# The order of tokens in a stored row of taps, and of positions in a value patch, in a deformable-convolution stage

### What does this kernel compute?

```python
def _dcn_core(v, offset, mask):           # bilinear sampling at 9 shifted points for each token and group
    ...
    acc = corner(y0, x0, wy0 * wx0)
    acc = acc + corner(y0, x1, wy0 * wx1)
    acc = acc + corner(y1, x0, wy1 * wx0)
    acc = acc + corner(y1, x1, wy1 * wx1)
    ...
    out = jnp.einsum('nglpc,nglp->nglc', acc, m)
...
x = x + _L0_conv_ref(_ln_c(x), ...)        # values, offsets and masks, _dcn_core, output projection
t = t + _L0_ffn_ref(_ln_t(t), ...)         # top-1 of 8 experts, 256 -> 1024 -> 256
```

### What does the change do?

A row of 64 tokens was stored in its natural order: block, then place in block. Now it is stored as place (8), then block (8). The two instructions that split the turned taps out of PSUM (ScalarE's copy and VectorE's subtraction) read PSUM and write in the new order. So the selection matmul, which took every eighth token of a row as its moving operand (bf16, 16 bytes apart), now takes eight neighbouring ones; it still holds four groups and all rows of blocks of the strip, so the number of matmuls and of weight loads is unchanged. The pixels of a patch are now counted row by row (y, then x) rather than column by column, in the selection matrix and in V. V is loaded by one DMA for each block (120 partitions, 1 KB each) where it was one for each patch row of a row of blocks (12 partitions 10 apart, 8 x 1 KB each).

```diff
+        def in_rows(ap):
+            return ap.rearrange("p h (y b x) -> p (h y) x b", b=W // BW, x=BW)
+
+        def by_place(ap):
+            return ap.rearrange("p h (y x b) -> p (h y) x b", b=W // BW, x=BW)
...
-                    nc.scalar.activation(KB[:, c % 2, 0], psK[:], ACT.Copy).then_inc(ks_high, 1)
+                    nc.scalar.activation(by_place(KB[:, c % 2, 0]), in_rows(psK[:]), ACT.Copy).then_inc(ks_high, 1)
...
-                    nc.vector.tensor_tensor(KS[:], psK[:], KB[:, c % 2, 0], ALU.subtract).then_inc(rest, 1)
+                    nc.vector.tensor_tensor(by_place(KS[:]), in_rows(psK[:]), by_place(KB[:, c % 2, 0]), ALU.subtract) \
+                        .then_inc(rest, 1)
...
-        V_IMG = [16 * RH * sum(len(strips[s]) for s in range(k, NS, 2)) for k in range(2)]
+        V_IMG = [16 * NBX * sum(len(strips[s]) for s in range(k, NS, 2)) for k in range(2)]
...
-                    for r in range(RH):
-                        corner = v_pad[n, BH * by + r, 0, 0:1]
-                        src = bass.AP(corner.tensor, corner.offset, [[C, RW], [BW * C, NBX], [1, C]])
-                        sp.dma_start(V[r:r + RH * (RW - 1) + 1:RH, s % 2, NBX * i:NBX * (i + 1)], src) \
+                    for bx in range(NBX):
+                        corner = v_pad[n, BH * by, BW * bx, 0:1]
+                        src = bass.AP(corner.tensor, corner.offset, [[WP * C, RH], [C, RW], [1, C]])
+                        sp.dma_start(V[:, s % 2, NBX * i + bx], src) \
                             .then_inc(v_in[s % 2], 16)
...
-                at = (BW - 1) * RH + BH - 1 - (px * RH + py)
+                at = (BH - 1) * RW + BW - 1 - (py * RW + px)
                 last = nc.tensor.matmul(psA[:, b % 4, a * size:(a + 1) * size], SEL[:, at:at + P],
-                                            KT[:, u % 2, :, py:py + BH * (nby - 1) + 1:BH, px::BW],
+                                            KT[:, u % 2, :, py:py + BH * (nby - 1) + 1:BH, NBX * px:NBX * (px + 1)],
                                             start=True, stop=True)
...
-    last = (BW - 1) * RH + BH - 1
+    last = (BH - 1) * RW + BW - 1
...
-            select[TAPP * g + tap, last + tap % 5 * RH + tap // 5] = 1
+            select[TAPP * g + tap, last + tap // 5 * RW + tap % 5] = 1
```

More of the change, by code:

```diff
@@ L783, in outputs @@
                 if h == 0 and i == 0:
-                    pe.wait_ge(v_in[s % 2], n * V_IMG[s % 2] + 16 * RH * sum(len(strips[k]) for k in range(s % 2, s + 1, 2)))
+                    pe.wait_ge(v_in[s % 2], n * V_IMG[s % 2] + 16 * NBX * sum(len(strips[k]) for k in range(s % 2, s + 1, 2)))
                 pe.wait_ge(d_out[r % 2], n * (ROWS // 2) + (r // 2 if r >= 2 else 0))
```

### What does the profiler show before the change?

How to read it: one execution, slowest core, us unless ns; L and a number is a source line. 1 busy time by engine, 2 the same in 40 slices (tenths; PEclk the granted TensorE clock), 3 DMA queues, 4 the chain that set the end, 5 groups by cost and what they waited for, 6 DMA issues and landing times. The chain is left out here.

```text
span 5047.0 us, 96713 instructions
## 1 busy us (share of the span) xinstructions
PE 4180.2 (83%) x33202; PEld 3416.3 (68%) x33202; DVE 2782.1 (55%) x5709; ACT 2171.4 (43%) x3576; POOL 1306.8 (26%) x1237
## 2 busy tenths in 40 slices
PE   7898898986388888899877759999999999997323
PEld 5666666664256666666666649999999999996222
DVE  1799999998423333333366665555555555553222
ACT  1355555554212121121122236666666666665222
POOL 0255555555401111111155530000000000001565
PEclk7999999998666667766755559999999999998555
DMA  3455555552377777877544443434444444433777
GB/s 103 130 165 166 163 167 169 173 159 96 91 174 188 192 190 187 195 184 192 140 139 140 140 147 131 156 135 151 137 149 144 142 149 137 155 131 118 256 242 248
DMA packets 529746, 803.76 MB, mean 159 GB/s; under 512 B 51803, under 2 KB 381373, under 8 KB 524341
## 3 DMA queue, kind: packets, MB, share of 16 engines
q1 hardware_dynamic: 421764, 497.21, 33.6%
q0 software_dynamic: 54000, 171.49, 10.3%
q10 hardware_dynamic: 53696, 131.29, 9.0%
HBM read 502.35 MB, written 297.47 MB: 158 GB/s over the span
## 5 line engine op out<-in xcount | busy, mean ns | idle before, releaser
L1537 DVE TENSOR_TENSOR h_split<-HM,h_split 128x512 fp32r<-128x512 f32 x568 | 386.7, 691 | 482.7 <-ACT h_split L1502 482.7
L1440 PE MATMUL psY<-w_split,h_split 128*128 128x256 f32 x2272 | 633.8, 279 | 0.0
L1441 PE MATMUL psY<-w_split,h_split 128*128 128x256 f32 x2272 | 627.8, 276 | 0.0
L1442 PE MATMUL psY<-w_split,h_split 128*128 128x256 f32 x2272 | 627.5, 276 | 0.0
L1520 ACT ACTIVATE HM<-psH,b_sb 128x512 f32<-128x512 f32 x568 | 390.6, 688 | 534.8 <-PE psH L1442 534.8
L435 DVE SCALAR_TENSOR_TENSOR psF<-XL,dw_sb,psF 128x512 f32<-128x512 f32 x768 | 547.1, 747 | 14.7 <-PE psF L397 13.5
L773 PE MATMUL psA<-KT,SEL 96*128 96x96 bf16 (+2 forms) x3072 | 484.4, 325 | 10.4 <-DVE SEL L730 10.3
L665 DVE COPY A<-psA 120x384 f32<-120x384 f32 (+2 forms) x384 | 197.0, 513 | 495.0 <-PE psA L773 494.6
L1427 POOL DMA_DIRECT2D ye<-Y x71 | 54.1, 762 | 1565.7 <-DVE Y L1564 1520.9
L1440 PE MATMUL psH<-x_split,w_split 128*128 128x512 f32 x1136 | 442.4, 389 | 8.2 <-DVE w_split L1537 8.2
L1442 PE MATMUL psH<-x_split,w_split 128*128 128x512 f32 x1136 | 448.5, 395 | 0.0
(11 more groups left out here) (177 smaller groups left out, 8086.8 us busy)
## 6 DMA issues: line engine op xcount, KB each, us to landing
w_sb<-in_w SPq DMA_DIRECT2D x142, 1024.0 KB, 8.2
V<-v_pad SPq DMA_DIRECT2D x880, 96.0 KB
taps_t<-KB SPq DMA_DIRECT2D x64, 768.0 KB, 3.7
KT<-taps_t ACTq DMA_DIRECT2D x144, 288.0 KB, 7.6
xe<-zero ACTq DMA_DIRECT2D x40, 1024.0 KB
p_XR<-xe SPq DMA_DIRECT2D x71, 512.0 KB, 4.7
ye<-Y POOLq DMA_DIRECT2D x71, 512.0 KB, 4.4
X<-in_x SPq DMA_DIRECT2D x64, 512.0 KB, 5.1
```

Source lines behind the costliest of these rows:

```text
L1440: nc.tensor.matmul(out, a[0], b[0], start=start, stop=False)
L1441: nc.tensor.matmul(out, a[0], b[1], start=False, stop=False)
L1442: return nc.tensor.matmul(out, a[1], b[0], start=False, stop=stop)
L1537: return nc.vector.tensor_tensor(part, whole, high, ALU.subtract)
```

### How fast was the old version?

| | |
|---|---|
| median of 3 runs | 5054.75 us (5048.63 to 5064.02) |
| the profiled execution: its time, its span | 5048.59 us, 5047.0 us |
| TensorE busy, of the span | 4180.2 us (83%) |
| VectorE busy | 2782.1 us (55%) |
| ScalarE busy | 2171.4 us (43%) |
| mean DMA traffic | 159 GB/s |
| the second stage's selection matmuls (L773) | 3072, 484.4 us busy |

### What was predicted before the run?

TensorE was taken to set the second stage's pace at 136 us an image, with DMA transfers next at 103. Half that room, about 17 us for each of 8 images, gave -136 us: 4920 us, 8 in 10 between 4810 and 5030.

### Faster or slower?

Faster: a run takes 3.4% less time than it did.

The changed kernel takes 4888.23 us (median of 4 runs, 4883.03 to 4896.68); the kernel before, in the same rounds, 5059.39 us. The ratio is 0.9659, with a 95% interval from 0.9626 to 0.9693: 171 us faster.

What follows compares the result with a forecast made beforehand.

Steps and rivals of the forecast that it cites:

- The forecast said 90: Second stage, selection matmul: with neighbouring elements 96 columns take about 90 ns of TensorE's time instead of 176.
- 260 were forecast: Second stage, TensorE: 3072 selection matmuls at 85 ns less each free 260 us, 33 us an image.
- half of the room: Second stage: half of the gap between 136 and 103 us is gained, about 17 us an image, 136 over 8 images.
- the transfers' floor: Second stage: DMA engines busy 0.76 of 136 us, so 103 us of transfers an image, unchanged in bytes.
- the strided reads of PSUM would cost nothing: Split of the taps: strided PSUM reads cost 1.04 ns a column, no more than the subtraction's 1.19; nothing added.
- the strongest way to a slower kernel: Second stage: V's loads hold 136 us an image and VectorE's subtraction doubles, 78 us, about 5130 us; slower: chance 0.08.

### Why was the prediction right, and where its terms were off?

The forecast was 4920 us, faster by 136; measured were 4888.23 us against 5059.39, faster by 171 (ratio 0.9659, interval 0.9626 to 0.9693). The direction, the place and the mechanism were right, and two sizes were off.

- The main cause is the selection matmul's moving operand. With its bf16 elements 16 bytes apart it took 176 ns of TensorE's time for 96 columns, at either level of the clock; with eight neighbouring ones in each 16 bytes it takes 68 (53 at the higher level, 91 at the lower). The forecast said 90. TensorE spends 192.5 us on these matmuls in place of 484.4, so 292 us were freed where 260 were forecast. That the two are this close is in part luck: the forecast took all 3072 matmuls for 96 columns wide, and 768 of them are narrower, so that its own 90 ns would free 198 us in the wide ones. With the new order of tokens and V's old loads the kernel took 4943 us against 5055 and has the same short matmul; with V's new loads and the old order it keeps 176 ns and took 5025. A run that read tokens 4 bytes apart had 69 ns. So it is the step of 16 bytes that was dear, and not any gap. The Trainium skill, page "SBUF — State Buffer", section "Door 1: The DMA port swizzle", says that successive reads within one 16-byte line run at full rate and want two hits on a line; the runs agree: eight hits and four hits cost 68 and 69 ns, one hit 176. Two hits were not run.

- The forecast kept half of the room between an image's 136 us and the 103 us of its transfers. That the transfers would stop the gain was right; the half was a choice that no row gave, and that it fitted is luck: with V's loads as they were, which is what the forecast reckoned with, the stage became 106 us shorter, 13 us an image and not 17. In the changed kernel TensorE freed 344 us in the stage and the stage became 154 us shorter, 1092 to 938; the rest became waits in front of the output matmuls, for V above all (73 to 189 us). With V's later loads left out the stage lasted 769 us, so V's transfers cost the changed kernel 169 us. Starting them two strips earlier, in four buffers, left 4876 us, not clear of 4888: what holds them is how fast they get through, not when they start.

- The term that was off is the transfers' floor, "103 us of transfers an image, unchanged in bytes". The bytes are unchanged, but with the new loads of V the DMA engines are busy for less time: 830 us of the second stage before, 848 with the order of tokens alone, 750 in the changed kernel, so 94 us an image. They are also fewer, 704 where there were 880, and the queue that issues them takes about 1 us for each. The forecast gave the new loads nothing. They are worth 0.56% alone, while TensorE is the limit (5025 against 5055), and 55 us on top of the new order of tokens (4943 to 4888), when the loads have become the limit. Adding 176 DMAs of 1 KB to the changed kernel cost 37 us (4925), so the number of DMAs matters by itself; how those 55 us divide between number and shape was not settled, since splitting two of eight loads in halves made the kernel slower than either form (5025).

- The forecast put nothing on a change of the granted clock. It rose from 0.70 to 0.77 over the stage, and the projection's matmuls, unchanged, fell from 306 to 264 us; one of them takes 0.67 us at the lower level and 0.33 at the higher.

- That the strided reads of PSUM would cost nothing was right: VectorE's subtraction takes 1217 ns and ScalarE's copy 1023 ns in both kernels, and the first stage's window is the same. So what the forecast named as the strongest way to a slower kernel, a subtraction that takes twice as long while the loads hold the stage, did not come.

### What carries over to other kernels?

Compare a matmul's forms by columns: a slope of 1.66 ns a column for bf16, with the same time at either level of the clock, was in the trace before anything was changed, and the runs show that it came from the layout of the moving operand. Putting neighbours within 16 bytes was done where the reordering cost nothing, in the instructions that split the taps. When a part that bounds a stage becomes much shorter, price what comes next from its own rows, with the number of its DMAs as well as their bytes; two parts of a change that meet one limit after the other can be worth more together (171 us) than their sum alone (112 and 30).

### What was not expected of the hardware?

The matmul with elements 16 bytes apart took 175 to 176 ns for 96 columns at either level of TensorE's clock, while the one with neighbouring elements went from 91 to 53 ns. The granted clock of the stage rose (0.70 to 0.77) while TensorE's idle time grew from 122 to 312 us; without V's later loads, at 165 us idle, it was 0.84. The queue that loads V started the next DMA about 1 us after one of 96 or 120 KB and 0.55 us after one of 1 KB, and 176 of these small ones cost 37 us. And 880 loads of V, part of them over 60 partitions, made a kernel 82 us slower than 880 over 12 partitions, at less DMA engine time for each MB (3.66 against 4.47 us); the reason was not found.
